# Turned maxima as whole-array products, side-by-side head projections, the router inside the last value products, and a reordered beginning and end

## The diff under test

- `mq`: VectorE's negated maxima are first spread by ScalarE over `mwide` (new event `me`, two copies a pair); two products of 128 output rows replace four of 64. The event comes after the value products of its turn.
- `pj`: both heads' projection products alternate, and the event stands ahead of its turn's scores.
- Router: its weights are 8 more columns of the value weights; the last group's value fills hold one block each, 264 columns wide, and `lg` is gone.
- Queries: ScalarE's rounding (`qh`) and GpSimd's remainder (`ql`) come one and two turns after the projection.
- Beginning: another order of `START`, `wf` loaded earlier, `swapped` ahead of `wg`.
- End: the last pair's additions are shared by VectorE (1st, 2nd, 6th) and GpSimd (3rd to 5th); the denominators of the last pair are in two parts, one ahead of the last value products (`dn`) and one behind them.

```diff
@@ -44,13 +44,17 @@
+WV = PAIRS * P + EXPERTS
...
-V_BLOCKS = CHUNK // (GROUP * P)
+LAST_GROUP = PAIRS // GROUP - 1
+V_BLOCKS = (2, 2, 2, 1)
...
+def adder(t):
+    n = t - TURNS * (PAIRS - 1)
+    return "dve" if n in (1, 2, TURNS - 2) else "pool"
...
 START = [
     ("lv", 0), ("wh", 0), ("wl", 0), ("ln", 0), ("xt", 0), ("lv", 1), ("xl", 0), ("ln", 1), ("f3", 0), ("lv", 2), ("rk", 0, 0), ("kk", 0, 0),
-    ("ln", 2), ("wf",), ("xt", 1), ("qp", 0), ("xl", 1), ("fe",), ("qs", 0), ("lv", 3), ("kf", 0, 0), ("ql", 0), ("f3", 1), ("f3", 2), ("f3", 3),
-    ("rk", 0, 1), ("kk", 0, 1), ("kn", 0, 0), ("xt", 2), ("ln", 3), ("gx",), ("xl", 2), ("kf", 0, 1), ("vw",), ("vl",), *mx_events(0, 0, 0),
-    ("rk", 0, 2), ("kk", 0, 2), ("kn", 0, 1), ("xt", 3), *mx_events(0, 0, 1), ("xl", 3), ("kf", 0, 2),
-    *mx_events(0, 1, 0), ("rk", 0, 3), ("kk", 0, 3), ("kn", 0, 2), *mx_events(0, 1, 1), ("wh", 1), ("wl", 1), ("kf", 0, 3), ("v", 0, 0), ("kn", 0, 3),
-    *mx_events(0, 2, 0), ("v", 0, 1), *mx_events(0, 2, 1), ("v", 0, 2), *mx_events(0, 3, 0), ("v", 0, 3), *mx_events(0, 3, 1), ("v", 0, 4),
-    ("kk", 1, 0), ("mq", 0), ("qp", 1), ("qs", 1), ("ql", 1),
+    ("xt", 1), ("ln", 2), ("wf",), ("qp", 0), ("xl", 1), ("fe",), ("qs", 0), ("lv", 3), ("kf", 0, 0), ("qh", 0), ("ql", 0), ("f3", 1),
+    ("rk", 0, 1), ("kk", 0, 1), ("kn", 0, 0), *mx_events(0, 0, 0), ("f3", 2), ("f3", 3), ("xt", 2), ("ln", 3), ("kf", 0, 1), ("xl", 2), *mx_events(0, 0, 1),
+    ("rk", 0, 2), ("kk", 0, 2), ("kn", 0, 1), ("gx",), *mx_events(0, 1, 0), ("xt", 3), ("vw",), ("vl",), ("kf", 0, 2), ("xl", 3), *mx_events(0, 1, 1),
+    ("rk", 0, 3), ("kk", 0, 3), ("kn", 0, 2), *mx_events(0, 2, 0), ("kf", 0, 3), *mx_events(0, 2, 1), ("wh", 1), ("wl", 1), ("v", 0, 0), ("kn", 0, 3),
+    *mx_events(0, 3, 0), ("v", 0, 1), *mx_events(0, 3, 1), ("v", 0, 2), ("v", 0, 3), ("kk", 1, 0), ("me", 0), ("mq", 0), ("qp", 1),
 ]
...
-QUERY_AT = -11
+QUERY_AT, QUERY_HIGH_AT, QUERY_LOW_AT = -11, -10, -9
...
-        at(cols, b + TURNS - last, "fold", p)
-        at(cols, b + (TURNS if last else DEN_AT), "den", p)
+        if last:
+            at(full, ALL - 1, "fold", p)
+            at(cols, ALL, "dn")
+            at(cols, ALL, "den", p)
+        else:
+            at(cols, b + TURNS, "fold", p)
+            at(cols, b + DEN_AT, "den", p)
...
+        at(cols, TURNS * p + MAX_TURNED_AT, "me", p)
+    for g in range(PAIRS // GROUP):
+        for s in range(BLOCKS // V_BLOCKS[g]):
+            at(full, GROUP * TURNS * (g - 1) + 1 + s * V_BLOCKS[g] // 2 * 2 if g else FIRST_VALUES_AT[s], "v", g, s)
+    for p in range(1, PAIRS):
         at(full, TURNS * p + MAX_TURNED_AT, "mq", p)
...
+    order = [("O", ALL - 2), ("dn",), ("O", ALL - 1), ("den", PAIRS - 1), ("oc", PAIRS - 1)]
+    cols[ALL].sort(key=order.index)
...
-            rows[t] = sorted(rows[t], key=lambda ev: ev[0] != "mx")
+            rows[t].sort(key=lambda ev: ev[0] != "mx")
+        rows.get(t, []).sort(key=lambda ev: ev[0] != "pj")
...
                 elif kind == "mq":
-                    pe.wait_ge(mneg_ready, ev[1] + 1)
+                    pe.wait_ge(mwide_ready, ev[1] + 1)
                     for i_q in range(OWN_BLOCKS):
-                        for h in range(2):
-                            n = OWN_BLOCKS * h + i_q
-                            last = mm(to[ROWS[h], P * i_q:P * (i_q + 1)], mneg[:, n:n + 1].to_broadcast([P, DH]), ident[:, :])
-                elif kind == "lg":
-                    for j in range(PER):
-                        at = slice(P * (PER * ev[1] + j), P * (PER * ev[1] + j + 1))
-                        last = three(to[:, EXPERTS * j:EXPERTS * (j + 1)], xh[:, at], xl[:, at], wr_high[:, :], wr_low[:, :])
+                        last = mm(to[:, P * i_q:P * (i_q + 1)], mwide[:, i_q, :], ident[:, :])
...
                     for i in range(OWN_BLOCKS):
-                        last = mm(to[:, D * i:D * (i + 1)], o_raw[ROWS[h], P * i:P * (i + 1)], wo[ROWS[h], p, :])
+                        for h in range(2):
+                            last = mm(slot(("pj", p, h))[:, D * i:D * (i + 1)], o_raw[ROWS[h], P * i:P * (i + 1)], wo[ROWS[h], p, :])
+                            if i == OWN_BLOCKS - 1:
+                                last.then_inc(filled, 1)
...
+                elif kind == "me":
+                    act.wait_ge(mneg_ready, ev[1] + 1)
+                    if ev[1]:
+                        act.wait_ge(filled, is_full(("mq", ev[1] - 1)))
+                    for i_q in range(OWN_BLOCKS):
+                        ins = act.copy(mwide[:, i_q, :].rearrange("p (h r) -> p h r", h=2),
+                                       mneg[:, :].rearrange("p (h i) -> p h i", i=OWN_BLOCKS)[:, :, i_q:i_q + 1].to_broadcast([P, 2, DH]))
+                    ins.then_inc(mwide_ready, 1)
...
-                    act.copy(v[g % 2][:, V_BLOCKS * s:V_BLOCKS * (s + 1), :], to[:, :]).then_inc(emptied["act"], 1)
+                    if g < LAST_GROUP:
+                        act.copy(v[g % 2][:, V_BLOCKS[g] * s:V_BLOCKS[g] * (s + 1), :], to[:, :]).then_inc(emptied["act"], 1)
+                    else:
+                        act.copy(v[g % 2][:, s, :], to[:, 0:GROUP * P])
+                        act.copy(logits[:, s, :], to[:, GROUP * P:GROUP * P + EXPERTS]).then_inc(emptied["act"], 1)
```

More of the change, by code:

```diff
@@ L46 @@
 ROWS = (TOP, BOT)
+WV = PAIRS * P + EXPERTS
 QSETS = 3
 READER = {"xt": "act", "rk": "dve", "hd": "dve", "qp": "dve", "fe": "act", "mx": "dve", "mq": "act",
-          "v": "act", "lg": "act", "ct": "dve", "ex": "dve", "den": "dve", "pj": "dve"}
+          "v": "act", "ct": "dve", "ex": "dve", "den": "dve", "pj": "dve"}
 RING_SLOTS = 3
-V_BLOCKS = CHUNK // (GROUP * P)
+LAST_GROUP = PAIRS // GROUP - 1
+V_BLOCKS = (2, 2, 2, 1)
 def reader(ev):
@@ L93 @@
 DEN_AT, PROJ_AT = TURNS + 2, TURNS + 3
-EXPERT_AT = {("gh",): 44, ("gl",): 44, ("lg", 0): 51, ("lg", 1): 53, ("lg", 2): 55, ("lg", 3): 55, ("lt",): 56, ("rank", 0): 56, ("rank", 1): 56,
+EXPERT_AT = {("gh",): 44, ("gl",): 44, ("lt",): 56, ("rank", 0): 56, ("rank", 1): 56,
              ("hd",): 57, ("rank", 2): 57, ("rank", 3): 57, ("ct",): 59, ("ex", 0, 0): 59, ("ex", 0, 1): 61, ("ex", 1, 0): 61, ("ex", 1, 1): 61}
@@ L130, in make_plan @@
         b = TURNS * p
-        for kind in ("qp", "qs", "ql"):
-            at(full, max(b + QUERY_AT, 0), kind, p)
+        at(full, max(b + QUERY_AT, 0), "qp", p)
+        at(full, max(b + QUERY_AT, 0), "qs", p)
+        at(full, max(b + QUERY_HIGH_AT, 0), "qh", p)
+        at(full, max(b + QUERY_LOW_AT, 0), "ql", p)
     for p in range(1, PAIRS):
@@ L137, in make_plan @@
     for p in range(1, PAIRS):
+        at(cols, TURNS * p + MAX_TURNED_AT, "me", p)
[3 more added lines that the diff above has]
+    for p in range(1, PAIRS):
         at(full, TURNS * p + MAX_TURNED_AT, "mq", p)
-    for g in range(PAIRS // GROUP):
-        for s in range(BLOCKS // V_BLOCKS):
-            at(full, GROUP * TURNS * (g - 1) + 1 + 2 * s if g else FIRST_VALUES_AT[s], "v", g, s)
     for ev, t in EXPERT_AT.items():
         at(full, t, *ev)
-    cols[ALL].sort(key=lambda ev: (ev[0] != "O" or ev[1] == ALL - 1, ev[0] != "den", ev[0] != "O"))
+    order = [("O", ALL - 2), ("dn",), ("O", ALL - 1), ("den", PAIRS - 1), ("oc", PAIRS - 1)]
+    cols[ALL].sort(key=order.index)
     plan = {n - len(START): [ev] for n, ev in enumerate(START)}
@@ L173, in is_read, with block_kernel @@
     return r, sum(reader(e) == r for e in FILLS[:FILL[ev] + 1])
-def block_kernel(nc, x_in, w_in, wv_in, wf_in, wo_in, bo_in, wr_in, wg_in, wd_in, cos_in, sin_in, swapped_in, four_in,
+def block_kernel(nc, x_in, w_in, wv_in, wf_in, wo_in, bo_in, wg_in, wd_in, cos_in, sin_in, swapped_in, four_in,
                  ident_in, tri_in, earlier_in, out):
@@ L203, in block_kernel @@
         wl = [sb(f"wl{s}", [P, KINDS * P], F32R) for s in range(2)]
-        wvh, wvl = sb("wvh", [P, PAIRS * P], F32R), sb("wvl", [P, PAIRS * P], F32R)
+        wvh, wvl = sb("wvh", [P, WV], F32R), sb("wvl", [P, WV], F32R)
         wo = sb("wo", [P, PAIRS, D])
@@ L212, in block_kernel @@
         mparts, mneg = sb("mparts", [P, 2 * OWN_BLOCKS, CHUNKS]), sb("mneg", [P, 2 * OWN_BLOCKS])
+        mwide = sb("mwide", [P, OWN_BLOCKS, P])
         inverse = sb("inverse", [P, OWN_BLOCKS, 2])
@@ L218, in block_kernel @@
         earlier = sb("earlier", [P, OWN_BLOCKS, BLOCKS])
-        wr, wg = sb("wr", [P, EXPERTS]), sb("wg", [P, HIDDEN])
-        wr_high, wr_low = sb("wr_high", [P, EXPERTS], F32R), sb("wr_low", [P, EXPERTS], F32R)
+        wg = sb("wg", [P, HIDDEN])
         wg_high, wg_low = sb("wg_high", [P, HIDDEN], F32R), sb("wg_low", [P, HIDDEN], F32R)
@@ L229, in block_kernel @@
         x = probs[:, SLOTS // 2:SLOTS, :, :, :].rearrange("p s h j q -> p (s h j q)").rearrange("p (b d) -> p b d", d=D)
-        wv_raw = sums[:, :, :, :, :].rearrange("p a b c d -> p (a b c d)")[:, 0:PAIRS * P]
+        wv_raw = sums[:, :, :, :, :].rearrange("p a b c d -> p (a b c d)")[:, 0:WV]
```

(54 more changed lines are left out.)

## The program it belongs to

```python
xn = _layernorm(x)
q, k, v = split(xn @ w_qkv.T)                     # 16 heads of 64
q = q * cos + rotate_half(q) * sin + fenc         # k alike; fenc = fourier @ w_fproj.T + b_fproj
attn = softmax(einsum('bhid,bhjd->bhij', q, k) * scale)
att = einsum('bhij,bhjd->bhid', attn, v) @ w_out.T + b_out
logits = xn @ w_router.T
topk_gates, topk_idx = top_k(softmax(logits), 2)  # cut by capacity, renormalised -> combine
hidden = silu(xn @ w_gate.T)
y = sum(combine[:, e:e + 1] * (hidden @ w_down[e].T) for e in range(8))
x = x + att + y
```

## Where the time went without the edit

| what | value |
|---|---|
| median of three runs | 314.21 us |
| profiled execution, its own time | 314.43 us |
| its span on the slowest core (core 1) | 312.6 us |
| TensorE busy | 281.4 us (90%) |
| VectorE / GpSimd / ScalarE busy | 205.6 / 157.9 / 129.7 us |
| mean granted TensorE clock of that core | 0.956 |
| chain that ended last, TensorE's share | 71% |
| ScalarE copy of one 128x512 value bank, mean | 588 ns |
| first scores of the first pair start at | 49.66 us |

### Profiler output for the unedited kernel

How to read it: one execution, slowest core, us unless ns; L and a number is a source line. 1 busy time by engine, 2 the same in 40 slices (tenths; PEclk the granted TensorE clock), 3 DMA queues, 4 the chain that set the end, 5 groups by cost and what they waited for, 6 DMA issues and landing times.

```text
span 312.6 us, 6403 instructions; the slowest of 8 cores (307.5 to 312.6 us)
## 1 busy us (share of the span) xinstructions
PE 281.4 (90%) x2494; PEld 209.2 (67%) x2494; DVE 205.6 (66%) x421; ACT 129.7 (41%) x202; POOL 157.9 (50%) x101
## 2 busy tenths in 40 slices
PE   7577987799898999999999999999999999997994
PEld 7454555567676767776777677767676777864653
DVE  1854655667667886788678677766876676067582
ACT  1457342325353444354534553364435334231211
POOL 0242202356747685778568856885697657400000
PEclk9978999699999999999999999999999999697899
DMA  6992002501224121112111311131111110000000
GB/s 119 300 283 107 0 1 61 142 17 36 59 60 156 34 63 35 36 34 61 34 36 36 77 32 30 43 77 31 30 45 34 35 29 8 2 0 2 0 2 18
DMA packets 10573, 17.21 MB, mean 55 GB/s; under 512 B 2630, under 2 KB 4264, under 8 KB 10288
## 3 DMA queue, kind: packets, MB, share of 16 engines
q1 hardware_dynamic: 10544, 16.81, 20.5%
HBM read 9.33 MB, written 0.13 MB: 30 GB/s over the span
## 4 chain that ended last, share of the span: by engine, by line
PE 71%; DVE 9%; ACT 6%; DMA 4%; POOL 3%; issue 3%; SPq 1%; DVEq 0%; ACTq 0%
PE ring L383 22%; PE scores_at L383 21%; PE oT L383 17%; PE k_bank L383 11%; DMA probs<-in_x 3%; DVE mparts L848 3%; POOL sums L301 2%; ACT probs L601 2%; DVE acc L892 1%; ACT v L689 1%; ACT probs L639 1%; DMA k_turn<-k_sin 1%; SPq L314 1%; DVE cos L751 1%; DVE k_bank L831 1%
## 5 line engine op out<-in xcount | busy, mean ns | idle before, releaser
L301 POOL TENSOR_TENSOR sums<-sums,probs 128x1024 f32<-128x1024 f32 x42 | 100.2, 2387 | 37.8 <-ACT probs L601 37.1
L848 DVE TENSOR_REDUCE mparts<-ring 128x1 f32<-128x512 f32 x128 | 82.4, 685 | 52.4 <-PE ring L383 51.1
L601 ACT ACTIVATE probs<-scores_at 128x1024 f32<-128x1024 f32 x64 | 65.8, 1027 | 77.5 <-PE scores_at L383 75.5
L383 PE MATMUL oT<-probs,v 128*64 128x256 f32 x512 | 64.1, 393 | 0.0
L383 PEld LDWEIGHTS oT<-probs,v 128*64 128x64 f32 x512 | 34.6, 140 | 22.0 <-issue 8.1
L383 PE MATMUL scores_at<-qh,kh 64*128 64x256 f32 x256 | 43.5, 337 | 3.5 <-ACT probs L601 3.5
L383 PEld LDWEIGHTS scores_at<-qh,kh 64*128 64x128 f32 x256 | 24.8, 190 | 18.4 <-issue 9.9
L383 PE MATMUL ring<-kh,qh 64*128 64x512 f32 x128 | 28.4, 438 | 9.6 <-DVE acc L892 4.0
L383 PE MATMUL scores_at<-ql,kh 64*128 64x256 f32 x256 | 36.8, 284 | 0.0
L383 PE MATMUL scores_at<-mq,share 64*128 64x256 f32 x256 | 36.8, 284 | 0.0
L383 PE MATMUL scores_at<-qh,kl 64*128 64x256 f32 x256 | 36.7, 283 | 0.0
(11 more groups left out here) (136 smaller groups left out, 453.3 us busy)
## 6 DMA issues: line engine op xcount, KB each, us to landing
k_turn<-k_sin SPq DMA_DIRECT2D x112, 64.0 KB, 2.1
w_raw<-in_w SPq DMA_DIRECT2D x6, 192.0 KB, 2.6
probs<-in_x SPq DMA_DIRECT2D x4, 256.0 KB, 7.1
cos<-in_cos SPq DMA_DIRECT2D x4, 256.0 KB, 7.6
sin<-in_sin SPq DMA_DIRECT2D x4, 256.0 KB, 9.1
swapped<-in_swapped SPq DMA_DIRECT2D x1, 1024.0 KB, 12.7
wd<-in_wd SPq DMA_DIRECT2D x1, 1024.0 KB, 5.3
probs<-in_four SPq DMA_DIRECT2D x4, 196.0 KB
```

Source lines behind the costliest of these rows:

```text
L301: eng.tensor_tensor(to, to if n > 1 else old, new, ALU.add).then_inc(summed, 1)
L383: return pe.matmul(o, l, r, start=start, stop=stop, skip_group_check=True)
L601: act.activation(probs[:, t % SLOTS, :, :, :].rearrange("p a b c -> p (a b c)"), scores_at[:, :, :].rearrange("p a b -> p (a b)"), ACT.Exp ...
L848: dve.tensor_reduce(mparts[:, OWN_BLOCKS * h + i_q, c:c + 1], to[:, :], AX.X, ALU.max).then_inc(emptied["dve"], 1)
```

## A guess before measuring

The prediction took TensorE to bound the kernel's middle and end. Gains of 5, 4.5, 3 and 3 us against a loss of 4 us summed to about minus 11.5 us, or 303 us, 8 times in 10 between 297 and 309.

## On the chip

Run time went down by 4.7%.

The changed kernel takes 299.95 us (298.82 to 300.49, four runs) where the kernel before took 314.45 us beside it: a ratio of 0.953, 95% interval 0.947 to 0.959. The profiled execution spans 297.7 us on its slowest core (core 7), with a granted TensorE clock of 0.965; the other cores span 288.5 to 296.4 us.

What follows compares the result with a forecast made beforehand.

Steps and rivals of the forecast that it cites:

- Query rounding: On ScalarE, rounding without a stall: minus 3 us together with the shared last additions and the later denominators.
- Router: On TensorE, 48 separate router products removed: 6.3 us, about 0.2 us given back by wider value products, counted as 5 us.
- Projections ahead of the scores: Score-maximum products mostly stop waiting 4.0 us for the accumulation, and heads may overlap in part: 4.5 us gained.
- The other half of the step: In the projections, heads in neighbouring row halves may overlap in part; counted within the 4.5 us.
- Turned maxima: At six pair boundaries, scores start 0.7 us later behind ScalarE's exponential and copies: plus 4 us, a loss.
- Beginning: Before the first scores, normalised chunks and key maxima come earlier: minus 3 us.
- most of TensorE's idle time lay in the first 55 us: Over the span, TensorE is 90% busy and most of its idle time lies in the first 55 us.
- The clock falling at every boundary: At six boundaries, a bare microsecond lowers TensorE's clock, some 3 us each: about 318 us; chance of slower 0.06.
- Shared last additions and later denominators: At the kernel's end: minus 3 us together with query rounding without a ScalarE stall.

## Looking back

### Why the prediction was right in its sum and wrong in two of its terms

The forecast of 303 us, 297 to 309, holds the measured 299.95; 14.5 us were gained where 11.5 had been forecast. The main cause of the gain is not the one that the prediction put first. It is that ScalarE no longer waits in its queue for the query sums of GpSimd. Rounding the queries one turn later, alone in the kernel before, gave 7.1 us (ratio 0.9775, 0.972 to 0.983), 5.3 of them in the pairs of heads that hold a rounding and some 2 in the last two pairs, at a higher granted clock; rounding them at once again in the changed kernel cost 11.3 us. ScalarE's idle time ahead of that rounding fell from 18.6 to 0.4 us.

That the sum came within 3 us is in part luck, as errors of both signs met in it: the term with the query rounding was at least 4 us too small, the router's gain, by its run, some 2 us too large, and the loss at the turned maxima, by the traces, more than 1 us too large.

- **Query rounding (failed step: "query rounding without a ScalarE stall, the shared last additions and the later denominators together at minus 3 us").** This term was mis-sized: the first of the three alone is 7 us. The rows of before show a rounding held 2.18 us for GpSimd, and an exponential that starts 173.64 - 171.41 = 2.2 us after the last of its scores was begun. The forecast named the stall but worked out no price for it. ScalarE is far from busy, but it empties the scores, the values and the turned maxima, and the turn took 4.25 us or more instead of 3.6 in each of five pairs; the first pair lost 1.35 us to the early rounding, by the run with the later queries alone. The Trainium skill says of ScalarE, VectorE and GpSimd that their "queues are strict FIFO" (PSUM — Partial Sum Buffer, Engine vs sequencer instructions). The trace agrees: the exponential, whose last score product was begun 1.4 us before the rounding (171.41 and 172.85), followed it.

- **Router (5 us expected as the largest term).** The router's 48 separate products are gone, but with them put back alone the changed kernel was only 2.9 us slower, good to some 2.5 us. (Of the last 24 products only the last nine stood at a lower clock, 0.21 instead of 0.11 us apart from 268.17 us on, and not all 24 as the forecast read it.) What the sum left out is the other side of the move: the last group's values come in one-block fills, each with two ScalarE copies, and pairs 5 and 6 take 30.4 and 29.85 us with them, 29.35 and 28.95 without. And the gain has a condition. In the kernel before, where ScalarE still stood for GpSimd, the router's move alone gave nothing (ratio 1.0026, 0.998 to 1.007): TensorE waited 4.7 us for the copies of the logits. Each of the two is worth some 4 us more undone in the changed kernel than made alone (11.3 against 7.1, 2.9 against a loss of 0.8 that is within its interval), each difference good to some 3 us. Pairs 5 and 6 show the place: with one-block fills the early rounding cost them 3.25 and 3.8 us, about half of it by a clock that fell behind the wait on most cores; without such fills putting it later gave them 0.65 and 1.05. So the parts' prices, taken one by one, do not add up to the whole: the four that were undone make 22.8 us where 14.5 were gained.

- **Projections ahead of the scores (4.5 us expected).** Right: with them put back behind the scores, head by head, the changed kernel was 5.3 us slower, and the 4.0 us wait of the maximum products for the accumulation came back exactly. The other half of the step, time saved by heads in neighbouring row halves that overlap, is not to be seen: the eight instructions of a pair's projections span 0.71 us head by head in the kernel before and 0.71 us alternating in the kernel after. The Trainium skill tells that products of few rows in distinct row groups run at the same time (TensorE: Matmul & The Clock Gate, Why this matters for your kernels). The trace agrees for the score products, which start two heads together every 0.12 us, and for the projections too: alternating, all eight start in pairs, 0.007 us apart. But head by head six of the eight start in pairs already, and the last starts 0.44 us after the first either way, so the alternation saved nothing.

- **Turned maxima (plus 4 us expected, a loss).** The sign holds by the traces, the size was too large: the forecast was 0.7 us at each of six boundaries between pairs. From the last turn's scores of a pair to the first of the next it took 3.65 to 3.75 us before (medians over the cores) and after 3.95 us at three boundaries and 4.1 to 4.65 at the other three, in sum 2.3 us more over the six. The forecast put ScalarE's two copies, its value copy and the way back one behind the other; in the trace the two copies (0.49 us) end under the value products, and 0.55 us stand bare at three of them, 0.7 to 1.25 at the others. No run isolates this part. With the later queries alone in the kernel before the six took 0.45 us less than before, so the maxima's part may be nearer to 2.8 us. That is argued from the traces, not shown.

- **Beginning (3 us expected).** With the old order of the beginning put back alone the changed kernel was 3.3 us slower, a ratio that rests on two runs of four; 2.65 us of it lie ahead of the first scores by the medians. The reading that most of TensorE's idle time lay in the first 55 us was wrong: 13.3 of 31.2 us did.

- **The clock falling at every boundary (the rival, put at 318 us; its 3 us at each of six boundaries on top of 303 would make 321).** It did not at these six: through pairs 2 to 6 and in the 4 us behind the boundary into pair 7 the granted clock is 1.00 on all eight cores, although TensorE stands bare for 0.55 to 1.25 us (medians over the cores) at each of them. At the seventh, into the last pair, TensorE stands 1.59 us, and there it did on four of the eight cores: the granted clock of the next 4 us is 0.50 to 0.62, and the last pair with the end takes 37.1 to 39.9 us on them, 35.75 on the other four.

- **Shared last additions and later denominators** were not run alone. The last pair with the end fell from 41.7 to 36.45 us. With the router's products alone put back it takes 3.15 us more and with the projections put back 1.75 more, both in part by a lower clock; how the whole divides between these, the additions, the denominators and the clock stays open.

### What to carry to other kernels

Idle time of an engine that is far from busy is free only if nothing behind the waiting instruction in its queue is wanted; look at what stands next in that queue, and put an instruction that waits for a slower engine a turn later, behind the work that others need. Before work is moved onto a producer that is "almost free", count the copies that empty its buffer and ask what the emptying engine is waiting for at that moment. Price parts of a change both alone and undone: where the two differ clear of the noise, another part of the change has altered what this one is worth.

### What the hardware showed that was not expected

The same instructions, after the same idle time, found a different clock on different cores. At the start of the last pair, with no router products left to fill it, TensorE stands 1.59 us on all eight cores. On four of them the scores behind it run at the lower clock, on the other four they do not. The timeline and the stretches of core 7, where they do:

```profile
256.25 1.03 PE L404 MATMUL ring<-ident,mwide 128*128 128x128 f32 x4 [1.59 <-ACT mwide L709]
257.79 0.58 PE L404 MATMUL scores_at<-qh,kh 64*128 64x256 f32 x2 [0.51 <-issue]
```

```profile
88.00:240.00 152.00, 147.16 (x1469) 113.23 (x1469) 115.77 (x210) 74.75 (x138) 110.66 (x63) 1.00 0.20 49
...
255.00:263.00 8.00, 6.24 (x36) 4.29 (x36) 0.69 (x4) 2.50 (x5) 3.62 (x2) 0.59 0.00 0
```

and of core 5, where they do not:

```profile
251.54 0.68 PE L404 MATMUL ring<-ident,mwide 128*128 128x128 f32 x4 [1.59 <-ACT mwide L709]
252.73 0.39 PE L404 MATMUL scores_at<-qh,kh 64*128 64x256 f32 x2 [0.51 <-issue]
```

```profile
250.00:255.00 5.00, 2.95 (x30) 2.34 (x32) 0.98 (x4) 2.78 (x5) 3.64 (x2) 1.00 0.00 0
255.00:263.00 8.00, 7.69 (x100) 6.19 (x98) 6.20 (x25) 3.13 (x6) 0.00 (x0) 1.00 0.01 2
```

The granted clock of 0.59 is mostly the 1.2 GHz level, 1.00 the 2.4 GHz one. The cores' spans go with it in part: 288.5 us for core 5 (mean clock 0.999), 297.7 us for core 7 (0.965). Of the nine microseconds between these two cores, which do the same work in the same order, 4.2 lie in the last pair with the end. Another 4.1 lie ahead of the first scores, where the granted clock is 1.00 on core 5 and 0.93 on core 7. Why one core loses the clock and another not, no run here tells.
